# Taking out 34 increments of an unwaited semaphore between VectorE's dependent pairs

## Chip, cores and metric

One Trainium2 chip, all 8 cores of it, one launch. Every core runs the same program on its own inputs. The metric is the device time of the slowest core in microseconds (us); lower is better.

## What is computed

Four residual blocks on 1024 tokens of 256 channels, in float32. Cut to what matters:

```python
x = x + attn_a(layernorm(x))   # rmsnorm, ternary weights, 16 heads with decay, chunks of 128, rmsnorm, ternary projection
x = x + ffn(layernorm(x))      # router over 8 experts, top 2, gelu of the experts, gated sum, out_w
x = x + attn_b(layernorm(x))   # two-factor q and k, causal linear attention, per-head rmsnorm, wo
x = x + ffn(layernorm(x))
```

A layernorm begins with mean and variance over the 256 channels. The ffn takes the two largest of 8 router logits of each token, and forms two gates from their difference.

## The kernel before

**Tiling.** Core c gives out tokens 128c to 128c+127. Because both attentions carry a state over the tokens, each core works through 8 tiles of 128 tokens, its own (OWN) among them, and those ahead of it that do not exist are zeros. `ORDER` gives the order of the tiles: 0, 1, 2, 3, 4, OWN, 5, 6. After them comes one more pass, LAST, which is attention b's output and the second ffn of the own tile alone.

**Queues.** There is no scheduler. Each engine has its instruction list written out by hand: a prologue (weights quantised and split in high and low parts, the projections of the first tiles), then a loop over `s` from 0 to 9 with one stage of several tiles in each turn, then the pass LAST as a tail. Engines meet at semaphores only. `since(eng, s, n)` is a wait for semaphore `s` to reach `n`.

**What the increments stand between.** VectorE (DVE) has four helpers in which one small instruction reads what the instruction right ahead of it on the same engine wrote. In each the first instruction increments a semaphore when it is done, the queue waits for it, `passed` is incremented by the queue, and the second instruction follows:

- `statistics(n)`, lines 1224 to 1230: `bn_stats` of tile n of `xs` (256 channels to 6 numbers), then `bn_aggr` to mean and variance. 8 calls, all in the prologue.
- `stats_x(u)`, from line 1313: the same pair on `xc`, the residual stream behind attention a, L1315 and L1318, then `var_f` (L1320). 9 calls, one of them in the tail.
- `choose(u)`, from line 1334: `tensor_reduce` of the router's logits (L1337), then `max` (L1341), then `dl` (L1343) and further small instructions up to `gates` (L1356). 9 calls, one in the tail.
- `stats_b(u)`, from line 1385: `bn_stats` (L1388), `bn_aggr` (L1391), then `var_b` (L1393). 8 calls.

`var_f` and `var_b` also read what the instruction ahead of them wrote, and wait for it, but with no increment of `passed` between.

**What follows the pairs.** In a turn of the loop, TensorE's (PE) `project_out` ends in L952. VectorE's `norm_sums` (`u`, L1273) reads it, GpSimd (POOL) takes the root (`r2m`, L365), VectorE forms the residual (`xc`, in the memory of `wqkv_f`, L1308), then come `stats_b`, `stats_x` and `mask(s + 1, 1)` (`pr`, L1266). GpSimd makes `rs_f` (L369) out of `var_f` and `rs_b` (L382) out of `var_b`, and has other work in its own queue between them (`biased_x` L377, `keys` L386). VectorE's `norm_b` (L1400) and `norm_x` (`xn`, in the memory of `wq_n`, L1327) follow the mask. TensorE's `turn_x` (L964) waits for `xn`; behind it in TensorE's queue stand the heads, the experts (L991), the router and all the rest of the turn.

```python
stats_b(s - 2)        # VectorE, in a turn's middle
stats_x(s)
mask(s + 1, 1)
norm_b(s - 2)
norm_x(s)
```

The queue's own increment is an instruction: `dve.sem_inc(passed, 1)` carries the wait ahead of it, and the second instruction of the pair then has no wait of its own. No line waits for `passed`.

Of the kernel before, what the change touches and what calls it, by code (L numbers as in the profile page):

```python
# [78 lines left out]
def build(nc, x, cst, small, rows, wqkv, wproj, bdiag, wq, wk, wv, wo, wexp, wlast, wout, out):  # L79
    with ExitStack() as ctx:  # L80
# [3 lines left out]
        def sem(name):  # L84
            return ctx.enter_context(nc.semaphore(name))
# [136 lines left out]
        def dense(n, f):  # L222
# [19 lines left out]
        s_e0, s_e1, s_ehi0, s_ehi1, s_elo0, s_elo1, s_r, s_mhi, s_mlo = (  # L242
            sem("s_e0"), sem("s_e1"), sem("s_ehi0"), sem("s_ehi1"), sem("s_elo0"), sem("s_elo1"), sem("s_r"),
            sem("s_mhi"), sem("s_mlo"))
        passed, st_out = sem("passed"), sem("st_out")

        p_st, p_mv, p_var, p_pow, p_rs, p_hn, p_hT, p_hi, p_lo = (
            sem("p_st"), sem("p_mv"), sem("p_var"), sem("p_pow"), sem("p_rs"), sem("p_hn"), sem("p_hT"), sem("p_hi"),
# [31 lines left out]
        def since(eng, s, n):  # L280

            if n > 0:
                eng.wait_ge(s, n)
# [904 lines left out]
        def _(dve):  # L1188
# [35 lines left out]
            def statistics(n):  # L1224
                if n < 2:
                    dve.wait_ge((ld_x0, ld_x)[n], 16)
                dve.bn_stats(st_a[:, n, :], xs[:, n, :]).then_inc(p_st, 1)
                dve.wait_ge(p_st, n + 1)
                dve.sem_inc(passed, 1)
                dve.bn_aggr(mv_a[:, n, :], st_a[:, n, :]).then_inc(p_mv, 1)  # L1230

            def variances(n0, n1):
# [80 lines left out]
            def stats_x(u):  # L1313
                since(dve, a_x, u + 1)
                dve.bn_stats(st_f[:], xc).then_inc(f_st, 1)  # L1315
                since(dve, f_st, u + 1)
                dve.sem_inc(passed, 1)
                dve.bn_aggr(mv_f[:], st_f[:]).then_inc(f_mv, 1)  # L1318
                since(dve, f_mv, u + 1)
                dve.tensor_scalar(var_f[:], mv_f[:, 1:2], LN_EPS, None, ALU.add).then_inc(f_var, 1)  # L1320
# [13 lines left out]
            def choose(u):  # L1334

                since(dve, f_lg, u + 1)
                dve.tensor_reduce(lg[:], TF[:, D:D + 2 * E].rearrange("p (w e) -> p e w", w=2), AX.X,  # L1337
                                  ALU.add).then_inc(f_g, 1)
                since(dve, f_g, G_STEPS * u + 1)
                dve.sem_inc(passed, 1)  # L1340
                dve.max(m8[:], lg[:]).then_inc(f_g, 1)  # L1341
                since(dve, f_g, G_STEPS * u + 2)
                dve.tensor_tensor(dl[:], m8[:, 0:1], m8[:, 1:2], ALU.subtract).then_inc(f_d, 1)  # L1343
                dve.max_index(ix[:], m8[:], lg[:]).then_inc(f_g, 1)
                since(dve, f_g, G_STEPS * u + 3)
                dve.tensor_copy(ixf[:], ix[:, 0:2]).then_inc(f_g, 1)
                since(dve, f_th, u + 1)
                dve.tensor_scalar(g12[:], c[:, C_SIGN:C_SIGN + 2], th[:, 0:1], 0.5, ALU.mult, ALU.add).then_inc(f_g, 1)
                since(dve, f_g, G_STEPS * u + 5)
                for i in range(2):  # L1350
                    dve.tensor_scalar(oh[:, i, :], c[:, C_IOTA:C_IOTA + E], ixf[:, i:i + 1], g12[:, i:i + 1],
                                      ALU.is_equal, ALU.mult).then_inc(f_g, 1)
                since(dve, f_g, G_STEPS * u + 7)

                since(dve, f_acc, E * u)
                dve.tensor_tensor(gates[:], oh[:, 0, :], oh[:, 1, :], ALU.add).then_inc(f_g, 1)  # L1356
                since(dve, f_g, G_STEPS * u + 8)
# [27 lines left out]
            def stats_b(u):  # L1385
                src = x2_own if u == OWN_U else x2
                since(dve, f_x, u + 1)
                dve.bn_stats(st_b[:], src).then_inc(k_st, 1)  # L1388
                since(dve, k_st, u + 1)
                dve.sem_inc(passed, 1)  # L1390
                dve.bn_aggr(mv_b[:], st_b[:]).then_inc(k_mv, 1)  # L1391
                since(dve, k_mv, u + 1)
                dve.tensor_scalar(var_b[:], mv_b[:, 1:2], LN_EPS, None, ALU.add).then_inc(k_var, 1)  # L1393
# [103 lines left out]
            magnitudes(0)  # L1497
            magnitudes(1)
            statistics(0)
            negative_decays()  # L1500
            mean_magnitude(0)
# [10 lines left out]
            lo_h(0)  # L1512
            ternary(1)
            statistics(1)
            centred(1)
            statistics(2)
            ternary(2)
            statistics(3)
# [28 lines left out]
            for s in range(NT + 2):  # L1547
# [19 lines left out]
                if 1 <= s <= NT:  # L1567
                    choose(s - 1)
# [26 lines left out]
                if s >= 2:  # L1595
                    stats_b(s - 2)
                if s < NT:
                    stats_x(s)
# [24 lines left out]
            lo_z(LAST)  # L1623
            residual_a(LAST)
            stats_x(LAST)
            norm_x(LAST)
            lo_x(LAST)
            choose(LAST)
            combine(LAST, 0)
            combine(LAST, 1)  # L1630
# [78 lines left out]
```

## Time and profile before

| | us |
|---|---|
| median of 3 runs | 229.73 |
| lowest and highest of them | 228.71, 229.96 |
| the profiled execution's own time | 230.49 |
| its span, slowest core (core 0) | 228.7 |
| its spans, all cores | 218.9 to 228.7 |
| busy PE, DVE, ACT, POOL in core 0 | 198.2, 162.0, 83.8, 61.8 |

The span runs from the first to the last instruction of a core. A busy time adds up what the profile records of an engine's instructions; semaphore instructions such as the increments are in no row and count as idle time ahead of the next instruction. An idle time in square brackets, or behind a bar, names what ended it.

### The profile page before, as it was taken

How to read it: one execution, taken by the hardware profiler on the slowest of the kernel's cores; microseconds unless marked ns; L12 is line 12 of the kernel's file. 1: busy time of each engine (PE TensorE's matmuls, PEld its weight loads, DVE VectorE, ACT ScalarE, POOL GpSimd, SP SyncE). 2: the span in 40 equal slices, each digit the busy share in tenths (PEclk: the TensorE clock that was granted, in tenths of full speed). 3: DMA queues.
4: the chain of work that ended last, by engine and by line, in shares of the span. 5: the costliest groups of instructions: out<-in, count | busy, mean ns of one | idle time of the engine just before them, and what ended most of it. 6: DMA issues, size and time to landing. Idle time of an engine off the chain costs nothing.

```text
span 228.7 us, 4341 instructions; the slowest of 8 cores (218.9 to 228.7 us)
## 1 busy us (share of the span) xinstructions
PE 198.2 (87%) x1530; PEld 171.2 (75%) x1530; DVE 162.0 (71%) x437; ACT 83.8 (37%) x204; POOL 61.8 (27%) x89
## 2 busy tenths in 40 slices
PE   3778577699989899899998999999959989996693
PEld 3778466599777687689897898988938768986582
DVE  4775879945477875997997979979787776315452
ACT  2385851240891543333331414313331151042230
POOL 1113799614124601505305014032040212101000
PEclk9999995555899999999999999999997999779889
DMA  5989930000000000000000000000000000000000
GB/s 154 256 276 312 286 115 0 3 0 0 3 1 0 3 1 0 3 0 3 0 4 1 0 3 0 0 3 1 3 0 0 0 0 3 4 0 0 0 0 23
DMA packets 3956, 8.36 MB, mean 37 GB/s; under 512 B 480, under 2 KB 1760, under 8 KB 3680
## 3 DMA queue, kind: packets, MB, share of 16 engines
q1 hardware_dynamic: 3936, 8.10, 11.8%
q8 instruction: 12, 0.20, 0.3%
q14 instruction: 8, 0.07, 0.1%
HBM read 7.96 MB, written 0.13 MB: 35 GB/s over the span
## 4 chain that ended last, share of the span: by engine, by line
issue 35%; PE 29%; DVE 10%; POOL 9%; DMA 7%; SPq 6%; ACT 2%; POOLq 0%; DVEq 0%
PE EX L991 10%; DMA rw<-in_rows 7%; PE KB L1030 6%; SPq L306 2%; PE S L888 2%; PE TA L910 2%; SPq L302 2%; PE TF L1009 2%; POOL wproj_f L377 2%; PE TA L923 2%; DVE pr L1266 1%; POOL r2m L365 1%; PE GB L1071 1%; POOL wqkv_f L337 1%; POOL we_f L386 1%
## 5 line engine op out<-in xcount | busy, mean ns | idle before, releaser
L1370 DVE SCALAR_TENSOR_TENSOR wout_f<-hb,gates,wout_f 128x256 f32<-128x256 f32 x63 | 32.2, 511 | 5.9 <-ACT hb L634 3.7
L991 PE MATMUL EX<-we_hi,x_hi 128*128 128x512 f32 x72 | 31.2, 434 | 1.6 <-ACT x_hi L622 1.1
L634 ACT ACTIVATE hb<-EX 128x512 f32<-128x512 f32 x36 | 21.4, 596 | 29.0 <-PE EX L991 29.0
L991 PE MATMUL EX<-we_lo,x_hi 128*128 128x512 f32 x72 | 29.6, 411 | 0.0
L991 PE MATMUL EX<-we_hi,x_lo 128*128 128x512 f32 x72 | 29.6, 411 | 0.0
L365 POOL TENSOR_TENSOR r2m<-u,mhalf 128x1 f32<-128x1 f32 x8 | 4.4, 552 | 69.6 <-DVE u L1273 69.6
L888 PE MATMUL S<-qT,kT 32*128 32x128 f32 x256 | 21.3, 312 | 0.1
L1266 DVE TENSOR_TENSOR pr<-S,decay 128x1024 f32<-128x1024 f32 x16 | 19.5, 1219 | 2.5 <-PE S L888 2.5
L888 PEld LDWEIGHTS S<-qT,kT 32*128 32x128 f32 x256 | 18.0, 212 | 2.2 <-issue 0.7
L991 PEld LDWEIGHTS EX<-we_hi,x_hi 128*128 128x128 f32 x72 | 14.2, 197 | 5.4 <-issue 1.7
L1030 PE MATMUL KB<-wb_hi,h_hi 128*128 128x256 f32 x52 | 16.6, 319 | 0.7 <-ACT we_f L676 0.6
L991 PEld LDWEIGHTS EX<-we_hi,x_lo 128*128 128x128 f32 x72 | 14.2, 198 | 3.4
L991 PEld LDWEIGHTS EX<-we_lo,x_hi 128*128 128x128 f32 x72 | 14.2, 197 | 2.0
L1030 PE MATMUL KB<-wb_hi,h_lo 128*128 128x256 f32 x52 | 15.2, 292 | 0.0
L1030 PE MATMUL KB<-wb_lo,h_hi 128*128 128x256 f32 x52 | 15.1, 291 | 0.0
L386 POOL TENSOR_TENSOR we_f<-we_f 128x256 f32<-128x256 f32 x9 | 6.9, 762 | 22.8 <-DVE we_f L1413 22.8
L676 ACT ACTIVATE we_f<-KB,c 128x256 f32<-128x256 f32 x8 | 3.8, 476 | 24.7 <-PE KB L1030 24.7
L910 PE MATMUL TA<-pr,vz 128*32 128x128 f32 x256 | 9.5, 293 | 3.4 <-DVE pr L1266 3.4
L1030 PEld LDWEIGHTS KB<-wb_hi,h_hi 128*128 128x128 f32 x52 | 10.4, 199 | 1.8 <-ACT we_f L676 0.8
L910 PEld LDWEIGHTS TA<-pr,vz 128*32 128x32 f32 x256 | 7.0, 116 | 5.0 <-DVE pr L1266 3.7
L1030 PEld LDWEIGHTS KB<-wb_lo,h_hi 128*128 128x128 f32 x52 | 10.4, 200 | 0.0
L1030 PEld LDWEIGHTS KB<-wb_hi,h_lo 128*128 128x128 f32 x52 | 10.4, 200 | 0.0
(228 smaller groups left out, 485.7 us busy)
## 6 DMA issues: line engine op xcount, KB each, us to landing
we_f<-in_wexp SPq DMA_DIRECT2D x2, 1024.0 KB, 15.2
xs<-in_x SPq DMA_DIRECT2D x1, 896.0 KB, 10.8
wqkv_f<-in_wqkv SPq DMA_DIRECT2D x2, 384.0 KB, 4.8
rw<-in_rows SPq DMA_DIRECT2D x1, 644.0 KB, 15.7
sbd<-in_wlast SPq DMA_DIRECT2D x2, 256.0 KB, 9.8
kT<-in_wlast SPq DMA_DIRECT2D x2, 256.0 KB, 10.9
c<-in_cst SPq DMA_DIRECT2D x1, 330.5 KB, 6.6
wproj_f<-in_wproj SPq DMA_DIRECT2D x1, 256.0 KB, 6.8
```

The costliest lines, as they stand in the source:

```text
L302: sp.dma_start(last_row[g], wlast[:, group(g)].to_broadcast([P, 512])).then_inc(ld_last, 16)
L306: sp.dma_start(to[:], w).then_inc(ld_fold, 16)
L365: pool.tensor_tensor(r2m[:], u2[:, 0:1], mhalf[:, 0:1], ALU.pow).then_inc(a_r2, 1)
L377: pool.tensor_tensor(xr[:, u % 2], xc, rw[:, R_OUTB:R_OUTB + D], ALU.add).then_inc(f_xr, 1)
L386: pool.tensor_tensor(to, f1, f2, ALU.mult).then_inc(k_prod, 1)
L634: act.activation(hb[:, g, :], EX[:, g % 2, :], ACT.Gelu_apprx_tanh).then_inc(f_gelu, 1)
L888: last = pe.matmul(S[:, 512 * j + P * i:512 * j + P * i + P], k_r, q_r, start=True, stop=True)
L910: last = pe.matmul(TA[ROWS * j:ROWS * j + ROWS, P * f:P * f + P], padded(ORDER[u])[:, 4 * f + j, e, :], pr[:, 4 * j + 2 * f + e, :], start ...
L991: last = pe.matmul(EX[:, g % 2, :], h[:, P * k:P * k + P], w[:, k, group(g)], start=(k == 0 and i == 0), stop=(k == KH - 1 and i == 2))
L1030: last = pe.matmul(to, h[:, P * k:P * k + P], w[:, k, col:col + D], start=(k == 0 and i == 0), stop=(k == KH - 1 and i == 2))
L1266: dve.tensor_tensor(pr[:, heads, :], S[:].rearrange("p (m t) -> p m t", t=P), factors, ALU.mult).then_inc(a_p, 1)
L1370: dve.scalar_tensor_tensor(out=acc[:, e % 2, :], in0=h, scalar=gates[:, e:e + 1], in1=acc[:, (e + 1) % 2, :], op0=ALU.mult, op1=ALU.add).t ...
```

## The change

The four `dve.sem_inc(passed, 1)` are deleted, and the semaphore `passed` with them. Every wait stays. With the increment gone, the wait is carried by the second instruction of the pair itself, as `var_f` and `var_b` carry theirs. VectorE's list is 34 instructions shorter (8 + 9 + 9 + 8); no other instruction changes its place on any engine, and lines behind line 1229 have numbers lower by 1 to 4.

```diff
-        passed, st_out = sem("passed"), sem("st_out")
+        st_out = sem("st_out")
...
                 dve.wait_ge(p_st, n + 1)
-                dve.sem_inc(passed, 1)
                 dve.bn_aggr(mv_a[:, n, :], st_a[:, n, :]).then_inc(p_mv, 1)
...
                 since(dve, f_st, u + 1)
-                dve.sem_inc(passed, 1)
                 dve.bn_aggr(mv_f[:], st_f[:]).then_inc(f_mv, 1)
...
                 since(dve, f_g, G_STEPS * u + 1)
-                dve.sem_inc(passed, 1)
                 dve.max(m8[:], lg[:]).then_inc(f_g, 1)
...
                 since(dve, k_st, u + 1)
-                dve.sem_inc(passed, 1)
                 dve.bn_aggr(mv_b[:], st_b[:]).then_inc(k_mv, 1)
```

## Rows read from the trace of the kernel before

**Rows 1.** The page: busy share by engine, core 0; then tenths in 40 slices.
```profile
PE 198.2 (87%) x1530; PEld 171.2 (75%) x1530; DVE 162.0 (71%) x437; ACT 83.8 (37%) x204; POOL 61.8 (27%) x89
...
PE   3778577699989899899998999999959989996693
...
PEclk9999995555899999999999999999997999779889
```

**Rows 2.** Stages of core 0: stretch, length, busy by engine, granted clock, DMA.
```profile
105.00:120.00 15.00, 15.00 (x140) 13.00 (x140) 13.19 (x38) 5.42 (x14) 4.90 (x7) 1.00 0.01 3
...
195.00:205.00 10.00, 9.44 (x56) 9.23 (x56) 1.88 (x5) 2.14 (x3) 0.73 (x1) 0.67 0.01 2
```

**Rows 3.** Waits of TensorE, core 0: total us, times, longest.
```profile
PE TF L964 <- DVE wq_n L1327: 3.5, 4, 1.3
```

**Rows 4.** Timeline of TensorE, core 0: start, us, instruction, idle ahead.
```profile
95.40 0.44 PE L964 MATMUL TF<-c,wq_n 128*128 128x128 f32 x2 [0.65 <-DVE wq_n L1327]
...
125.99 0.44 PE L964 MATMUL TF<-c,wq_n 128*128 128x128 f32 x2 [0.77 <-DVE wq_n L1327]
...
169.82 0.44 PE L964 MATMUL TF<-c,wq_n 128*128 128x128 f32 x2 [1.34 <-DVE wq_n L1327]
...
212.65 0.44 PE L964 MATMUL TF<-c,wq_n 128*128 128x128 f32 x2 [0.74 <-DVE wq_n L1327]
```

**Rows 5.** VectorE's groups by line: count, busy us, mean ns, idle before, releaser.
```profile
L1318 DVE BATCH_NORM_AGGREGATE mv_f<-st_f 128x2 f32<-128x6 f32 x9 | 1.6, 182 | 1.3
...
L1341 DVE MAX8 m<-lg 128x8 f32<-128x8 f32 x9 | 1.5, 170 | 1.3
...
L1391 DVE BATCH_NORM_AGGREGATE mv_b<-st_b 128x2 f32<-128x6 f32 x8 | 1.5, 182 | 1.2
L1230 DVE BATCH_NORM_AGGREGATE mv_a<-st_a 128x2 f32<-128x6 f32 x8 | 1.5, 182 | 1.2 <-DVE st_a L1227 0.2
...
L1320 DVE TENSOR_SCALAR var_f<-mv_f 128x1 f32<-128x1 f32 x9 | 1.4, 154 | 0.3
...
L1393 DVE TENSOR_SCALAR var_b<-mv_b 128x1 f32<-128x1 f32 x8 | 1.2, 154 | 0.3
```

**Rows 6.** Timeline of VectorE, core 0, `head_sums`: a reduction and its reader.
```profile
204.99 0.42 DVE L1464 TENSOR_REDUCE u<-wqkv_f 128x16 f32<-128x256 f32 x1 [2.12 <-ACT wqkv_f L546]
205.44 0.17 DVE L1466 TENSOR_SCALAR u<-u 128x16 f32<-128x16 f32 x1
```

**Rows 7.** Timeline of VectorE, core 0, one turn's middle.
```profile
121.42 0.42 DVE L1388 BATCH_NORM_STATS2 st_b<-we_f 128x6 f32<-128x256 f32 x1
121.99 0.18 DVE L1391 BATCH_NORM_AGGREGATE mv_b<-st_b 128x2 f32<-128x6 f32 x1
...
125.13 0.81 DVE L1327 TENSOR_SCALAR wq_n<-wqkv_f,mv_f,rs_f 128x255 f32<-128x255 f32 x1
```

**Rows 8.** Timeline of GpSimd, core 0, the same stretch.
```profile
123.29 0.55 POOL L369 TENSOR_TENSOR rs_f<-var_f,mhalf 128x1 f32<-128x1 f32 x1 [2.40 <-DVE var_f L1320]
...
125.02 0.77 POOL L386 TENSOR_TENSOR we_f<-we_f 128x256 f32<-128x256 f32 x1
```

**Rows 9.** Timeline of VectorE, core 0: waits that follow pairs elsewhere.
```profile
31.77 0.52 DVE L1426 TENSOR_TENSOR sm<-sm,rw 128x8 f32<-128x8 f32 x2 [1.43 <-DMA rw<-in_rows]
...
165.00 0.22 DVE L1273 TENSOR_SCALAR u<-TA,usc 128x1 f32<-128x1 f32 x1 [0.44 <-PE TA L952]
...
217.36 0.35 DVE L1367 TENSOR_SCALAR wout_f<-hb,gates 128x256 f32<-128x256 f32 x1 [0.72 <-ACT hb L634]
```

**Rows 10.** Spans and clocks of three cores.
```profile
core 0: 228.7 us, clock 0.918
...
core 3: 227.2 us, clock 0.917
...
core 7: 218.9 us, clock 0.975
```

**Rows 11.** Timeline of TensorE, core 3: the same wait as in rows 4.
```profile
171.59 0.44 PE L964 MATMUL TF<-c,wq_n 128*128 128x128 f32 x2 [1.33 <-DVE wq_n L1327]
```

## Prediction

> **What bounds the kernel now.** First the page [rows 1]. TensorE is recorded busy for 198.2 of 228.7 us, VectorE for 162.0; the slices after the ninth show TensorE at 8 and 9 tenths almost everywhere. The stage view says the same of a loop turn: from 105 to 120 us TensorE is busy for all of the 15.00 us, VectorE for 13.19 [rows 2]. So in the loop VectorE's time costs only where TensorE stands still for it. The waits of TensorE name one such place above all: `turn_x` (L964) waits for `norm_x`'s result four times, 3.5 us together [rows 3]. The timeline gives the four: 0.65 us at 95.40, 0.77 at 125.99, 1.34 at 169.82 and 0.74 at 212.65 [rows 4]. I looked for the same waits in the seven other cores: the first three stand in all of them with the same lengths to 0.02 us, and 30.6 and 43.8 us apart, as here. All four wait for a chain that passes through `stats_x`, and the first three for one through `stats_b` as well. That is where the change can pay.
>
> **What one increment costs.** The increments are in no row, so their price is read from the gap ahead of the second instruction of each pair. The four second instructions show 1.3, 1.3, 1.2 and 1.2 us of idle time for 9, 9, 8 and 8 of them: 5.0 us over 34, 0.147 us each [rows 5]. The nearest thing without an increment is in the same helpers: `var_f` and `var_b` also read what the instruction ahead wrote and wait for it, and show 0.3 and 0.3 us for 9 and 8, 0.035 us each [rows 5]. Is it the longer instruction ahead that makes the gap wide? `head_sums` has a reduction over 256 columns, as long as `bn_stats` (0.42 us), with a reader that waits for it and no increment: it ends at 204.99 + 0.42 = 205.41 and the reader starts at 205.44, 0.03 us later [rows 6]. Against that `bn_stats` at 121.42 ends at 121.84 and `bn_aggr` starts at 121.99, 0.15 later [rows 7]. So length is not it. I take 0.147 - 0.035 = 0.112 us for each increment. The bounds: nothing, if the gap belongs to what these two kinds of instruction do with each other, and 0.147, if the whole gap went. 34 x 0.112 = 3.8 us of VectorE's queue (0 to 5.0).
>
> A rule speaks against this price. The Trainium skill, "VectorE: DVE Perf Modes", section "Rules for kernel authors", says of chained VectorE operations to keep the number of operations small, "not sems". By it the sum would be 0 instead of what follows. It is a rival below.
>
> **Where it lies, pair by pair.**
> - *`statistics`, 8 in the prologue, 0.9 us of VectorE.* Hidden: behind all of them VectorE waits 1.43 us for the DMA of `rw` [rows 9], which no compute releases. The cover is thicker than the 0.9 us, and with them gone that wait only grows. On a core whose DMA lands earlier, the last four would be on VectorE's way, 4 x 0.112 = 0.45 us; in core 0 I count nothing.
> - *`choose`, 9, 1.0 us.* In the tail `gates` is ready well ahead of the first gelu: VectorE then waits 0.72 us for it [rows 9], so nothing there. In the loop `choose` stands in front of `u` (L1273), and `u` has its own releaser, TensorE's projection: at 165.00 VectorE waited 0.44 us for it [rows 9]. In other turns the two arrive close together. I count nothing, and 3 x 0.112 = 0.34 us as the bound for the three waits of the loop.
> - *`stats_b` and `stats_x` ahead of the waits at 95.40, 125.99 and 169.82.* Both pairs lie in the chain u, r2m, xc, stats_b, stats_x, then root on GpSimd and mask on VectorE side by side, then `norm_x`, `turn_x`. Each is 2 x 0.112 = 0.22 us earlier, and each wait is longer than that (0.65 at least), so TensorE gets all of it. Does GpSimd hold it up? At 125.99 the wait ends with `norm_x`, which takes 0.81 us and ends 0.15 us after GpSimd's L386 does (125.94 and 125.79) [rows 7, 8]. But that L386 stands in a row that begins with `rs_f`, released by `var_f` after 2.40 us of idle time [rows 8]. The row moves as a whole with `var_f`. 3 x 0.22 = 0.67 us.
> - *The same pairs in the other turns.* TensorE does not wait at `turn_x` there. `norm_x` being earlier changes nothing, and it has to be earlier only by what TensorE gained before, which it is. Nothing.
> - *The tail, wait at 212.65 of 0.74 us.* Only `stats_x` is left in the chain: 0.11 us.
> - *The waits themselves.* They stay, now carried by the second instruction of the pair, as `var_f` carries its own. Nothing is moved behind another queue, and no DMA, GpSimd or SyncE instruction is added or removed. The cost is the 0.035 us that is taken off above.
>
> Sum: 0.67 + 0.11 = 0.8 us off core 0. The profiled execution took 230.49, against a median of 229.73 of the runs shown; 230.49 - 0.8 = 229.7, and against the median 229.73 - 0.8 = **229.0 us**, a third of a per cent. About 0.5% (1.15 us) is what a measurement of this kernel can tell from no change, so this forecast lies inside "the same". What is late next: the waits in rows 4 remain, at 0.43, 0.55, 1.12 and 0.63 us, for GpSimd's roots and the mask.
>
> **The rivals.**
> - *More of the 3.8 us counts.* For it: TensorE's busy time is modelled, VectorE is at 13.2 of 15 us, and in some turns `norm_x` ends shortly before `turn_x` begins, so waits could hide in TensorE's row. The 26 pairs of loop and tail are worth 26 x 0.112 = 2.9 us: 226.8. Also for it: a low clock costs core 0 time. From 195 to 205 us the granted clock was 0.67 [rows 2], and shorter waits ahead of it could leave it high. From the last of the three waits to the end core 0 needs 228.7 - 169.8 = 58.9 us, core 3 only 227.2 - 171.6 = 55.6 [rows 10, 11], 3.3 us less. Against it: most of these pairs have a wait for TensorE behind them. Between 227 and 228.5.
> - *Nothing changes at all*, 229.7: the gap belongs to the pair and stays, as the rule quoted above would have it, or the roots on GpSimd end the waits at fixed times. For it: `bn_stats` and `bn_aggr` never stand here without the increment. Against it: `max` behind a reduction has 1.3 us over 9, the same 0.14 [rows 5], and `head_sums` shows 0.03 with a reduction too [rows 6].
> - *Slower: the clock falls once more in the core that ends last.* The granted clock was 5 tenths in four slices of core 0 (34 to 57 us) and 7 in two near 195 us [rows 1, 2], and the spans go from 218.9 at a mean clock of 0.975 to 228.7 at 0.918 [rows 10]: the clock, not the work, makes the difference between cores. Every time in the program moves by tenths of a us, and a stretch at the lower of the two levels (1.2 for 2.4 GHz) may open where core 0 had none. The price of one such stretch is the 3.3 us above: 229.0 + 3.3 = 232.3. It decides from a stretch that costs more than 0.8 + 1.15 = 1.95 us. Against it: eight cores with unlike DMA arrivals already draw these stretches anew in every run, and the slowest of the eight still comes out within 228.71 to 229.96; core 0 has two of them already.
> - *The change does not do what it says:* nothing waits for the semaphore and no wait goes, so I give this nothing.
>
> **How the numbers follow.** The forecast, 0.4 to 1.15 us saved, 0.54. Nothing (within 0.4 of before), 0.14. More than 1.15 us saved, 0.26. Slower by over 1.15 us, 0.06. That makes faster 0.26, the same 0.68, slower 0.06. The range takes in the forecast with its bounds (0 to 0.8 + 0.45 + 0.34 = 1.6 us saved, 228.1 to 229.7), half a us above for the scatter of the runs, and most of the first rival: 227.4 to 230.2.
>
> **What would show it.** The gap ahead of L1229, L1316, L1338 and L1387 (their new lines) falls from 0.147 to about 0.035 us; VectorE's busy time stays at 162 us. TensorE's waits for `norm_x` go to about 0.43, 0.55, 1.12 and 0.63 us, and the distances between the first three shrink from 30.6 and 43.8 us by 0.2 us each. The wait for `rw` in the prologue stands or grows. Wrong in its price, if the gaps stay over 0.1 us; wrong in its cover, if the distances shrink by more than 0.4 us each; wrong in its last step, if the distances shrink as said and the slowest core's tail or prologue moves by more than 1 us either way at another clock.

## The result, and the profile after

The changed kernel took 227.34 us (median of 19 runs), the kernel before 229.87 us beside it (19 runs): ratio 0.988, 95% interval 0.983 to 0.992. Forecast was 229.0, in a range of 227.4 to 230.2. The direction was right and the size was not: 2.5 us, where 0.8 were forecast. The ratios compare fast executions alone, which leaves out those with one die over 1% longer than the other at a lower clock or over 1.5% above the fastest, while medians and means take in all executions.

VectorE's groups by line, core 1 (the slowest of this execution; columns as in [rows 5]):

```profile
L1316 DVE BATCH_NORM_AGGREGATE mv_f<-st_f 128x2 f32<-128x6 f32 x9 | 1.6, 183 | 0.3
L1338 DVE MAX8 m<-lg 128x8 f32<-128x8 f32 x9 | 1.5, 170 | 0.3
L1387 DVE BATCH_NORM_AGGREGATE mv_b<-st_b 128x2 f32<-128x6 f32 x8 | 1.5, 182 | 0.3
L1229 DVE BATCH_NORM_AGGREGATE mv_a<-st_a 128x2 f32<-128x6 f32 x8 | 1.5, 182 | 0.3
...
L1318 DVE TENSOR_SCALAR var_f<-mv_f 128x1 f32<-128x1 f32 x9 | 1.4, 154 | 0.3
```

The last column, the idle time ahead, was 1.3, 1.3, 1.2 and 1.2 in [rows 5]. It is 4 x 0.3 = 1.2 us over 34 now, 0.035 each, the same as for `var_f`. So each increment cost 0.11 us, as forecast. The turn's middle shows it pair by pair, in the timeline of VectorE:

```profile
118.13 0.42 DVE L1385 BATCH_NORM_STATS2 st_b<-we_f 128x6 f32<-128x256 f32 x1
118.58 0.18 DVE L1387 BATCH_NORM_AGGREGATE mv_b<-st_b 128x2 f32<-128x6 f32 x1
...
121.60 0.81 DVE L1325 TENSOR_SCALAR wq_n<-wqkv_f,mv_f,rs_f 128x255 f32<-128x255 f32 x1
```

From the start of `bn_stats` to that of `norm_x` it is 3.47 us, where [rows 7] have 3.71. TensorE's timeline has the four waits of [rows 4]:

```profile
92.16 0.44 PE L964 MATMUL TF<-c,wq_n 128*128 128x128 f32 x2 [0.42 <-DVE wq_n L1325]
...
122.47 0.44 PE L964 MATMUL TF<-c,wq_n 128*128 128x128 f32 x2 [0.53 <-DVE wq_n L1325]
...
166.06 0.44 PE L964 MATMUL TF<-c,wq_n 128*128 128x128 f32 x2 [1.12 <-DVE wq_n L1325]
...
210.97 0.44 PE L964 MATMUL TF<-c,wq_n 128*128 128x128 f32 x2 [0.62 <-DVE wq_n L1325]
```

0.42, 0.53, 1.12 and 0.62 us, where 0.43, 0.55, 1.12 and 0.63 were forecast. The first three are 30.31 and 43.59 us apart (30.59 and 43.83 before), so 0.28 and 0.24 less. All this adds up to less than 1 us. The cores of this execution:

```profile
core 0: 222.8 us, clock 0.939
core 1: 225.6 us, clock 0.932
...
core 4: 218.4 us, clock 0.969
...
core 7: 218.4 us, clock 0.967
```

The spans lie 7 us apart with one program, 10 us in [rows 10], and the longer ones go with the lower clocks. So the slowest core's time is the path plus what its clock draws. In the two profiled executions the draw shows: the slowest core comes to its second `norm_x` at 74.24 us with the change and at 77.26 before, 3.0 us earlier, in a stretch where the path above has nothing. The open question is whose the other 1.5 us of the median are.

### The profile page after: what moved, and what is told of

Its sections match the earlier page's. It is cut to its first block, busy times and chain, and to the rows that moved or that the text cites. A ratio compares the mean times of both kernels' runs of the same rounds, so it can differ in the third digit from the quotient of the medians.

```text
span 225.6 us, 4307 instructions; the slowest of 8 cores (218.4 to 225.6 us)
## 1 busy us (share of the span) xinstructions
PE 194.0 (86%) x1530; PEld 168.2 (75%) x1530; DVE 162.6 (72%) x437; ACT 83.6 (37%) x204; POOL 61.0 (27%) x89
## 4 chain that ended last, share of the span: by engine, by line
issue 34%; PE 33%; POOL 9%; DVE 7%; DMA 7%; SPq 6%; ACT 3%; POOLq 0%; DVEq 0%
PE EX L991 9%; DMA wk_n<-in_wk 7%; PE KB L1030 6%; SPq L302 2%; PE TA L923 2%; PE S L888 2%; PE S L799 2%; PE TA L910 2%; PE TF L1009 2%; PE EX L823 2%; POOL wproj_f L377 2%; PE GB L1071 1%; DVE pr L1265 1%; POOL r2m L365 1%; SPq L304 1%
## 5 line engine op out<-in xcount | busy, mean ns | idle before, releaser
L991 PE MATMUL EX<-we_hi,x_hi 128*128 128x512 f32 x72 | 30.6, 425 | 1.6 <-ACT x_hi L622 1.1
L991 PE MATMUL EX<-we_lo,x_hi 128*128 128x512 f32 x72 | 28.9, 402 | 0.0
L991 PE MATMUL EX<-we_hi,x_lo 128*128 128x512 f32 x72 | 28.9, 402 | 0.0
L888 PE MATMUL S<-qT,kT 32*128 32x128 f32 x256 | 19.4, 292 | 0.2 <-DVE pr L1265 0.2
L888 PEld LDWEIGHTS S<-qT,kT 32*128 32x128 f32 x256 | 16.4, 195 | 2.2 <-issue 0.8
L991 PEld LDWEIGHTS EX<-we_hi,x_hi 128*128 128x128 f32 x72 | 13.7, 190 | 5.2 <-issue 1.7
```

The costliest lines, as they stand in the source:

```text
L888: last = pe.matmul(S[:, 512 * j + P * i:512 * j + P * i + P], k_r, q_r, start=True, stop=True)
L991: last = pe.matmul(EX[:, g % 2, :], h[:, P * k:P * k + P], w[:, k, group(g)], start=(k == 0 and i == 0), stop=(k == KH - 1 and i == 2))
```

## Experiments

Two theories. **Path and draw:** the increments cost only what they take from VectorE's queue where TensorE waits, about 1 us; the rest is the luck of the stretches at the lower clock. **Clock:** the change itself makes these stretches rarer. Three yardsticks serve. First, the distance from the second to the eighth start of `norm_x` in VectorE's timeline: in that part of the loop (77 to 169 us in core 0 before) the granted clock is 1.00, the full level, in every core of every profile, and in one kernel its eight cores agree to 0.2 us. A turn below is the stretch from one start of `norm_x` to the next. Second, the mean over all eight cores and all executions, which draws far less than the slowest core. Third, kernels in which the clock hardly falls. Intervals behind a +- are two standard errors over executions.

### Which increments

`prologue8` leaves out the increment of `statistics` alone, `loop26` the other three, `norms17` those of `stats_x` and `stats_b`, `choose9` that of `choose`; `doubled68` has each twice:

```diff
 # doubled68, at all four places
                 dve.sem_inc(passed, 1)
+                dve.sem_inc(passed, 1)
```

> Only the 8 increments of statistics are gone. By my prediction they are hidden behind the DMA of rw: no change, 229.9 (ratio 1.00). By theory 'clock, prologue' they bring VectorE's first masks and the first heads forward and shorten the stretch at the lower clock between 34 and 57 us: 1.5 to 2 us faster, ratio about 0.992.

> Only the 26 increments of stats_x, choose and stats_b are gone. By my prediction 0.8 us faster, ratio 0.9965, and TensorE's waits for norm_x at 0.43, 0.55, 1.12 and 0.63 us. By theory 'clock, loop' the first turns' pairs shorten the stretch at the lower clock too: 2.5 us faster, ratio 0.989. By 'clock, prologue' 0.8 us.

> Only the 17 increments of stats_x and stats_b are gone. The distances between the same instruction of successive turns, which agree in all cores to 0.02 us, showed the loop 0.7 us shorter with all 26 gone. My prediction's path has these 17 alone in it: 0.8 us off the median (229.9 to 230.5 before, so ratio 0.9965), all of the loop's 0.7 us. Theory 'choose counts too': the turns between the waits stay longer than in loop26 by up to 0.1 us each. Theory 'clock, loop' (the pairs shorten stretches at the lower clock): over 1.5 us off the median.

> Only the 9 increments of choose are gone. My prediction: nothing, ratio 1.000, every distance between turns as before. 'choose counts too': 0.1 us in each turn in which VectorE has no wait between choose and u, 0.3 to 0.6 us in all, ratio 0.998.

> Every increment twice, 68 in all. If one increment costs 0.112 us and nothing else happens, the gap ahead of the second instruction grows from 0.147 to about 0.26 us, TensorE's waits for norm_x grow by 0.22 us each in the loop, and the time by 0.8 us plus what the choose pairs add once VectorE is late there (up to 0.34): ratio 1.003 to 1.005. By the clock theories it grows by 2.5 us or more, ratio 1.011. If the second increment of a pair costs less than the first (only the one that carries the wait is dear), the gap stays under 0.2 us and the time within 0.3 us of before.

Second and eighth `norm_x` in VectorE's timeline, slowest core of each. Of the kernel before:

```profile
77.26 0.71 DVE L1327 TENSOR_SCALAR wq_n<-wqkv_f,mv_f,rs_f 128x255 f32<-128x255 f32 x1
...
169.04 0.72 DVE L1327 TENSOR_SCALAR wq_n<-wqkv_f,mv_f,rs_f 128x255 f32<-128x255 f32 x1 [0.52 <-POOL rs_f L369]
```

Of `norms17`:

```profile
81.37 0.71 DVE L1326 TENSOR_SCALAR wq_n<-wqkv_f,mv_f,rs_f 128x255 f32<-128x255 f32 x1
...
172.59 0.73 DVE L1326 TENSOR_SCALAR wq_n<-wqkv_f,mv_f,rs_f 128x255 f32<-128x255 f32 x1 [0.52 <-POOL rs_f L369]
```

Of `loop26`:

```profile
75.75 0.70 DVE L1326 TENSOR_SCALAR wq_n<-wqkv_f,mv_f,rs_f 128x255 f32<-128x255 f32 x1
...
166.68 0.73 DVE L1326 TENSOR_SCALAR wq_n<-wqkv_f,mv_f,rs_f 128x255 f32<-128x255 f32 x1 [0.51 <-POOL rs_f L369]
```

The distances over the eight cores of each, and the times (median of the slowest core; mean over cores and executions; ratio to the kernel before beside it):

| kernel | distance, us | slowest, us | mean core, us | ratio |
|---|---|---|---|---|
| before (92 executions) | 91.74 to 91.86 | 230.5 | 223.8 +- 0.3 | |
| choose9 | 91.71 to 91.87 | 229.73 | 223.9 +- 0.9 | none given (6 runs) |
| norms17 | 91.22 to 91.31 | 228.78 | 223.6 +- 0.8 | 0.996 (0.990 to 1.002) |
| loop26 | 90.89 to 91.05 | 228.01 | 222.6 +- 0.6 | 0.992 (0.988 to 0.996) |
| changed kernel | 90.91 to 91.05 | 227.34 | 222.1 +- 0.4 | 0.988 (0.983 to 0.992) |
| prologue8 | 92.05 to 92.25 | 230.67 | 223.1 +- 0.6 | 0.991 (0.973 to 1.009) |
| doubled68 | 92.95 to 93.09 | 232.16 | 225.9 +- 0.5 | 1.004 (0.998 to 1.010) |

`choose` alone: nothing, as forecast. The norm pairs alone: 0.5 us. Both together: 0.8. Are the missing 0.3 us the price of the `choose` pairs? The turns say no. The first five of the six take 77.64 us in norms17 and 77.64 in loop26 (mean of the cores), 78.42 before: the norm pairs give 0.8 there by themselves. All of the 0.3 sits in the sixth, where norms17 needs 13.6 to 13.7 us and before and loop26 need 13.3 to 13.4. In it VectorE stands still among the gated sums, ahead of that turn's `choose`:

```profile
160.87 1.00 DVE L1369 SCALAR_TENSOR_TENSOR wout_f<-hb,gates,wout_f 128x256 f32<-128x256 f32 x2
162.32 1.00 DVE L1369 SCALAR_TENSOR_TENSOR wout_f<-hb,gates,wout_f 128x256 f32<-128x256 f32 x2 [0.46 <-DVE wout_f L1369]
```

These four instructions run without a gap in loop26, and the gap of 0.46 us stands at this one place in all eight cores of norms17. Two more kernels have such a gap, also at one instruction and in all eight cores. In `doubled68` one of the eight gaps of `statistics` is 0.65 us where the others are 0.24. In `prologue8`, whose loop is the text of before, one gap of a turn's middle is 0.50 where it is 0.15 elsewhere, and that turn takes 15.95 us for 15.61, which makes its distance 0.3 us longer than before:

```profile
124.37 0.42 DVE L1387 BATCH_NORM_STATS2 st_b<-we_f 128x6 f32<-128x256 f32 x1
125.29 0.18 DVE L1390 BATCH_NORM_AGGREGATE mv_b<-st_b 128x2 f32<-128x6 f32 x1 [0.50 <-DVE st_b L1387]
```

No profile of before, its controls, the change, loop26, choose9 or the kernels with idle matmuls shows a gap over 0.2 us behind an instruction of VectorE's own. The three kernels have one profile each, and where the gaps come from is open. So norms17 does not price the `choose` pairs, and no run here shows that taking them out gains anything in the loop.

`doubled68` bears out the price by itself. Its groups by line:

```profile
L1320 DVE BATCH_NORM_AGGREGATE mv_f<-st_f 128x2 f32<-128x6 f32 x9 | 1.6, 182 | 2.2 <-DVE st_f L1316 2.2
L1344 DVE MAX8 m<-lg 128x8 f32<-128x8 f32 x9 | 1.5, 170 | 2.2 <-DVE lg L1339 2.2
...
L1395 DVE BATCH_NORM_AGGREGATE mv_b<-st_b 128x2 f32<-128x6 f32 x8 | 1.5, 182 | 1.9 <-DVE st_b L1391 1.9
L1231 DVE BATCH_NORM_AGGREGATE mv_a<-st_a 128x2 f32<-128x6 f32 x8 | 1.5, 182 | 2.3 <-DVE st_a L1227 2.3
```

The first three groups, which hold no such stray gap, have 6.3 us over 26, 0.24 each. That is 0.10 more than with one increment, though the second carries no wait: the price is the instruction's own. Adding costs more than taking away gains, 1.2 against 0.8 us of distance. Each of the six turns is longer by 0.18 to 0.26 us in `doubled68`; with the increments gone they are shorter by 0.21, 0.24, 0.05, 0.23, 0.06 and 0.01 us.

The slowest core is the poorer witness. `loop26` took 2.5 us less than the kernel before beside it (228.01 against 230.49), which is what the clock theory said and not the 0.8 of the path, but its mean clock is 0.948 against 0.946, within the scatter. `doubled68` has 0.948 too, with twice the increments. `prologue8` did not settle its question: the ratio's interval holds 1. Its mean core is 1.0 +- 0.8 us under that of the kernel before in the same session, 0.7 under all of them, and its mean clock higher, 0.953 against 0.946. At the same clock nothing of this is left (next section), but whether its clock is higher by the edit or by the draw is open.

The Trainium skill, "VectorE: DVE Perf Modes", section "Rules for kernel authors", would have the number of semaphores not matter. For an increment that stands in the queue by itself these traces say 0.11 us each by taking away and 0.10 by adding. For the increments that instructions carry no run here shows a cost: `var_f` behind `bn_aggr` has one and a wait on it, and 0.035 us of gap in all.

### The same kernel against itself, and the change again

> The kernel before, unchanged, to have the span and granted clock of every core over many executions. The change took 2.5 us off the median, and its profiled execution shows the pairs' gaps shrunk as forecast (0.8 us on the path of the loop and the tail), so 1.7 us are not accounted for. Theory 'draw': they are the luck of the stretches at the lower clock in the executions compared; then the control's cores show about the same mean clock as the change's (0.950) and a mean core span only 0.8 us over the change's 222.1, i.e. 222.9. Theory 'clock': the change itself shortens the stretches at the lower clock; then the control's mean clock is lower, near the 0.941 of the one profiled execution, and its mean core span near 224.5 to 225. Against the kernel before: ratio 1.00.

> The kernel before once more, beside the change on one chip, for the mean over cores of span and granted clock. So far: mean core 223.8 us before, 222.1 with the change, i.e. 1.7 us, of which the distances between turns account for 0.8 in the loop and some 0.1 in the tail. Expected: 223.8 us, mean clock 0.946, a core under 0.928 in 7 of 10 executions.

> The changed kernel once more. If the clock part of the gain belongs to the change: mean core 222.1 us, clock 0.950, a core under 0.928 in 3 of 10 executions, slowest core 2 to 2.5 us under control2's. If it was a draw: mean core 222.8, and as many cores under 0.928 as in control2, slowest core about 1 us under it.

> The kernel before a third time. control2, the same text as before, came out 1.5% under it (ratio 0.985, interval 0.983 to 0.988), so the interval of one comparison does not hold what the slowest core draws. Pooled so far (93 executions): slowest core 230.1 us, mean core 223.7, mean clock 0.947, a core under 0.928 in 61 of 93. Expected: the same again within 1 us, 230 us.

> The change a third time, beside control3. Pooled so far (26 executions): slowest core 228.1 us, mean core 222.3, mean clock 0.948, a core under 0.928 in 8 of 26. If only the path's 0.96 us belong to the change and the rest is a draw: slowest core 229.1, mean core 222.8, a core under 0.928 in 6 of 10. If the change also makes the worst draw rarer: slowest core under 228, a core under 0.928 in 3 of 10 or fewer.

`control`, `control2` and `control3` are the kernel before to the letter. They came out at 230.28, 227.47 and 229.34 us, with ratios to the kernel before, run in the same sessions, of 0.998 (0.992 to 1.004), 0.985 (0.983 to 0.988) and 0.990 (0.984 to 0.997). Two of three intervals leave out 1, for a text without any difference. One such comparison of this kernel tells its time to about 1.5%, not to the 0.5% that the prediction took. `change2` gave 227.47 us (6 runs), ratio 0.984 (0.978 to 0.989); `change3` 227.23 (8 runs), 0.980 (0.968 to 0.992).

All controls together (32 executions) against all executions of the change (34):

| | slowest core | mean core | mean clock | executions with a core under 0.928 |
|---|---|---|---|---|
| controls | 229.3 +- 0.6 | 223.8 +- 0.3 | 0.947 | 15 of 32 |
| change | 228.1 +- 0.9 | 222.2 +- 0.4 | 0.949 | 9 of 34 |
| difference | -1.2 +- 1.1 | -1.6 +- 0.5 | +0.0015 +- 0.003 | |

Against the kernel before itself (92 executions: slowest 230.4, mean core 223.8, 65 with a core under 0.928) the slowest core gains 2.3 us. But the controls gain 1.1 us on it as well, at the same mean core. That much of a difference between slowest cores needs no change of the program. `control2` gave no core under 0.928 in 5 executions, where 7 in 10 were expected of it.

The clock can also be taken out by calculation. A straight line of mean core against mean clock, with a level for each kernel, fits the 212 executions without idle matmuls; it falls by 1.35 us for each 0.01 of clock. At the same mean clock the levels stand, against the kernel before and its controls together, at -1.3 +- 0.2 us for the change, -1.0 +- 0.3 for loop26, -0.2 +- 0.3 for norms17, -0.1 +- 0.4 for choose9, +0.1 +- 0.3 for prologue8 and +2.3 +- 0.3 for doubled68. They stand in the order of the distances. Of the 1.6 us of the table some 0.2 go with the clock.

### Taking the low clock away

`warm_before`, `warm2_before` and `warm3_before` add matmuls of ones that nothing reads, where TensorE would wait; `warm_after` and the others are the same edits to the changed kernel. They write a part of TA before its first use or of S between two uses. The first edit:

```diff
+            def keep_busy(n):
+                for _ in range(n):
+                    pe.matmul(TA[:, D:D + P], ones[:], ones[:], start=True, stop=True)
...
+            keep_busy(6)
             fold(0)
             scores(0, 0)
             turn_h(3)
+            keep_busy(5)
             fold(1)
             scores(0, 1)
+            keep_busy(14)
```

The second adds 25 more, from the last turn on (into S, with `keep_s` or the kernel's own `keep_clock`):

```diff
+                if s == NT:
+                    keep_s(5)
                 if 1 <= s <= NT:
                     turn_x(s - 1)
...
+                if s == NT:
+                    keep_s(4)
...
+            keep_clock(2)
             state_b(7)
...
-            keep_clock(8)
+            keep_clock(12)
             turn_z()
+            keep_clock(4)
             project_out(LAST)
-            keep_clock(9)
+            keep_clock(11)
             turn_x(LAST)
+            keep_clock(4)
             router(8)
```

The third changes four numbers in the prologue:

```diff
-            warm_up(9)
+            warm_up(15)
...
-            keep_busy(6)
+            keep_busy(12)
             fold(0)
...
-            keep_busy(5)
+            keep_busy(8)
             fold(1)
             scores(0, 1)
-            keep_busy(14)
+            keep_busy(20)
```

> The kernel before with 25 idle matmuls of TensorE in the prologue (6 ahead of the first fold, 5 ahead of the second, 14 ahead of the first heads), where TensorE otherwise waits 2.1, 1.6 and 3.4 us. They write a part of TA that nothing has used yet. If the stretches at the lower clock between 34 and 62 us come from these waits, the mean clock rises from 0.946 to 0.955 or more, the slowest core loses the longest stretch, and the time falls by 2 to 4 us: 226 to 228. If not, it stays within 0.5 us, or is slower by the matmuls that run past their cover (up to 3 us).

> The same 25 matmuls in the changed kernel. Both theories take away the draw of the long stretch, so the difference to warm_before is what the increments cost by themselves: 0.8 us by my prediction (ratio to warm_before 0.9965), 2 us or more if the increments cost more than their place in the loop's waits shows. If the idle matmuls bring the clock back, this is the fastest kernel: 225 to 227.

> warm_before with idle matmuls also where TensorE waits from 165 us on: 5 ahead of turn_x(7), 4 ahead of its experts, and 16 more around the passes of the tail. If these waits make the stretches at the lower clock behind 165 us, the mean clock rises from 0.968 to over 0.98, the slowest core loses up to 4.8 us of the distance from the eighth norm_x to the end (59.8 where all stretches fall, 55.0 where one does), and the time is 224 to 226. If not, it is 228, as warm_before.

> The same with the increments gone. With few stretches at the lower clock left in both, the difference to warm2_before is the price of the increments by their place in the waits: 1.0 us in the mean over cores. If it is 2 us again, there is something in the increments that neither the turns' distances nor the clock shows. Expected 223 to 225 us, the fastest of all.

> warm2_before with 21 more idle matmuls in the prologue (15 in place of 9 ahead of the second turn_h, 12 for 6, 8 for 5 and 20 for 14 at the three places before). If the prologue's last stretches at the lower clock go, the mean clock rises from 0.989 to 0.995 and the cores differ by their DMAs alone: 221 to 222.5 us. If the matmuls outlast their waits, the first heads come later, by up to 1 us, and nothing is won.

> The same with the increments gone. Path alone: mean core 1.0 us under warm3_before's, slowest core 1.0 us under it (220 to 221.5). The longest stretch at the lower clock, which one core of warm2_after and of warm_after drew (44 to 62 us, 5 to 6 us dearer) and none of warm_before and warm2_before: if the change brings it about, it comes here again and in warm3_before not.

| | slowest, us | mean core | mean clock | ratio to the kernel before |
|---|---|---|---|---|
| warm_before | 228.16 | 222.6 +- 1.2 | 0.968 | 0.997 (0.990 to 1.003) |
| warm_after | 226.14 | 220.8 +- 0.5 | 0.972 | 0.988 (0.982 to 0.994) |
| warm2_before | 222.91 | 218.9 +- 0.4 | 0.989 | 0.964 (0.959 to 0.968) |
| warm2_after | 225.69 | 218.4 +- 0.8 | 0.987 | none given |
| warm3_before | 222.23 | 218.3 +- 0.2 | 0.997 | 0.962 (0.950 to 0.974) |
| warm3_after | 222.48 | 218.1 +- 1.3 | 0.991 | 0.958 (0.940 to 0.976) |

Cores of the profiled execution of `warm3_before`:

```profile
core 0: 217.9 us, clock 0.999
core 1: 217.7 us, clock 1.000
core 2: 217.5 us, clock 1.000
core 3: 218.0 us, clock 0.999
...
core 5: 219.3 us, clock 1.000
core 6: 219.5 us, clock 0.991
core 7: 217.5 us, clock 0.999
```

Of `warm3_after`:

```profile
core 0: 216.5 us, clock 0.999
core 1: 216.3 us, clock 0.998
core 2: 216.7 us, clock 1.000
...
core 4: 219.7 us, clock 1.000
core 5: 216.7 us, clock 1.000
core 6: 217.1 us, clock 1.000
core 7: 216.8 us, clock 0.997
```

At the full clock most cores stand about 1.0 us apart: 217.5 to 218.0 against 216.3 to 217.1. One core of each is later at the full clock (219.3 and 219.7 us); it is late already in the prologue, where its fifth `centred` (VectorE's `hn`, L1243 before) starts at 43.03 and 44.32 us and that of the others at 40.7 to 41.8. The median over all cores and executions is 218.0 against 217.1. The pieces are those of the normal kernels: 91.71 to 91.79 us of distance against 90.88 to 90.93, so 0.83 in the loop, and from the eighth `norm_x` to the ninth 39.28 against 39.12 at the least, so 0.15 in the tail. That is what the 34 increments cost on the path: 1.0 us. For the slowest core the pairs are no measure with 6 runs each: it draws even here. `warm2_after`, slower than `warm2_before`, had one core with a stretch at the lower clock in its profiled execution. Its stages (columns as in [rows 2]) show it:

```profile
42.00:62.00 20.00, 18.01 (x132) 16.33 (x136) 11.04 (x23) 5.89 (x16) 8.04 (x12) 0.57 0.00 1
62.00:90.00 28.00, 25.64 (x232) 21.07 (x225) 21.01 (x59) 16.91 (x43) 7.42 (x10) 1.00 0.01 2
```

From the fifth `centred` to the second `norm_x` that core needs 36.4 us, the others of the same execution 30.2 to 31.9. It is the stretch that core 0 had before (5 tenths in [rows 1]), and it comes with the increments and without them. Counting cores that need 33.9 us or more, it is 14 of 32 in the four profiles of the kernel before and its controls (5, 2, 1 and 6) and 2 of 24 in the three of the change, but 5 of 8 in `norms17` and 2 of 8 in `doubled68`, so the number of increments does not order it. With the idle matmuls it is one of eight in `warm_after` and `warm2_after`, and none in `warm_before`, `warm2_before`, `warm3_before` and `warm3_after`.

## Why the prediction was off

- *Price of an increment, 0.112 us:* right. It went away as forecast, and a second one costs 0.10.
- *The four waits of TensorE:* right to 0.02 us each.
- *The norm pairs, 0.67 us in the loop:* a little small, 0.8 measured. The turns give 0.21, 0.24, 0.05, 0.23 and 0.06 us in both kernels without these pairs, norms17 and loop26: three times 0.22 as forecast, and 0.1 in turns that were counted as nothing. TensorE's two distances shrank by 0.28 and 0.24 for the 0.2 forecast.
- *`choose`, counted as nothing:* right alone. That norms17 and loop26 differ by 0.3 us is no price of these pairs, as the stray gap of 0.46 us shows.
- *The tail, 0.11 us:* 0.15. *The prologue, nothing:* with the clock at its full level the fifth `centred` stands at 41.57 and 41.60 us in the mean of the cores, no difference that shows in a spread of 40.7 to 44.3.
- *Sum 0.8 us:* the path gives 1.0.
- *Scatter:* this is the step that failed. The prediction added half a us above, and took about 0.5% as what can be told, from three runs within 1.3 us. The same text differs from itself by up to 1.5% in the median, and the slowest core of the controls is 1.1 us under that of the kernel before in the mean. The range left nothing below for such a draw, and the result lies 0.06 us under its end. The prediction had named the sign of this itself, distances that shrink as said and a slowest core whose prologue or tail moves by more than 1 us at another clock: its second `norm_x` came 3.0 us earlier.
- *First rival (more counts, or the clock gives time back):* its time came nearest, 227 to 228.5 us. Its first mechanism did not come: the 26 pairs are not all on the path (1.0 of 2.9 us). Its second, the clock, is not shown: the mean clock with the change is 0.949 against 0.947, within the scatter of 0.003.
- *The rival that nothing changes:* refuted, by the gaps and by `doubled68`. *The rival of a further clock stretch:* its price of 3.3 us was of the right order (33.9 to 36.5 us of the distance where others need 30.2 to 31.9), and it did not decide here.

So of the 2.5 us the path explains 1.0, and the rest is in the main a draw of the slowest core that went the change's way. Open: the mean core gained 1.6 +- 0.5 us, 1.3 +- 0.2 at the same mean clock, and the path explains 1.0. The rest can be scatter, early-DMA cores in the prologue, or a clock effect of a few tenths of a us. And whether the change makes the worst draw rarer (9 of 34 executions against 15 of 32 of the controls, 65 of 92 of the kernel before) is not settled, as the controls and the kernel before differ as much between themselves.

## What to carry to other kernels

Read the price of an instruction that the profile does not list from the gap that it leaves, against a like pair without it, and check by doubling it. Count it where the waiting engine waits. Doubling checks the price and not the gain: it lengthened every turn, and taking away shortened three. Before a difference between two partial edits is given to the part in which they differ, find its place in the timeline: here 0.3 us lay at an instruction that neither edit touches. Where the slowest of eight cores draws its clock, run the kernel before under another name first: it told more about the measurement here than any interval, and yardsticks inside the trace settled what the total time could not. The larger gain lay beside the change: 50 and 71 idle matmuls in TensorE's waits took some 4% off the kernel before (ratios 0.964 and 0.962).

## Not expected of the hardware

The granted clock rose when TensorE's waits were filled. With 25 idle matmuls in the prologue's waits the mean clock of the kernel before went from 0.947 to 0.968, with 25 more from the last turn on to 0.989, and with 21 more in the prologue to 0.997; the slowest core went from 230 to 228, 223 and 222 us. TensorE is at the full level of 2.4 GHz nearly throughout then, and a core without any low stretch takes 217.5 us, where the program without the idle matmuls took 218.9 to 228.7.

Three kernels have a gap of VectorE at one instruction, the same one in all eight cores (0.46, 0.50 and 0.65 us, where its like have none, 0.15 and 0.24), and the others have none, the four profiles of the kernel before and its controls included. Each of the three has one profile. Its cause is open.
